# A two-layer transformer kernel: first layer in another order, with four sequences' up and gate products in halves

## The chip, the cores and the metric

The kernel runs on one core of a Trainium2 chip. The metric is the device time of one execution in microseconds. Several executions were timed, and one more was recorded by the hardware profiler.

## What is computed

Eight sequences of 256 tokens by 256 features go through two layers, all in float32. Cut to what matters:

```python
# layer 0, for each sequence (c: conditioning row)
h = rmsnorm(x, norm1_w) * (1 + sc_msa) + sh_msa
q, k, v = h @ qkv_w.T                       # 16 heads of 16
q, k = rope3d(rmsnorm(q)), rope3d(rmsnorm(k))
x = x + g_msa * (softmax(q @ k.T / 4) @ v @ proj_w.T + proj_b)
h2 = rmsnorm(x, norm2_w) * (1 + sc_mlp) + sh_mlp
x = x + g_mlp * ((silu(h2 @ w1.T) * (h2 @ w3.T)) @ w2.T)   # up, gate, down; hidden 682
# layer 1: layernorm, 16 heads of 64, softmax attention, gelu MLP of 1024
```

## The kernel before

Everything is written out by hand: five instruction streams (TensorE or PE, VectorE or DVE, ScalarE or ACT, GpSimd or POOL, and SyncE, SP, which issues the loads), joined by semaphores. Tokens and features stand 128 to a partition tile, so a sequence is two tiles each way.

The order of work is a software pipeline. Each stream runs the same loop over passes `n` from -2 to 17 and, inside a pass, over eighths `u` from 0 to 7. In pass n the attention of sequence n (0 to 7: first layer, 8 to 15: second layer) is at work; `b = n-1` and `d = n-2` are the sequences whose attention is done, `e = n+1` and `f = n+2` those that come. In the first layer a pass holds, for different sequences:

- for f: the normalised tokens are turned (`turned("xnT")`), ACT scales and shifts them (`modulated`), `q_and_k` makes two banks of queries and keys; ACT stores square and copy (`raw_heads`), DVE makes the head norms (`head_sums`, `head_norms`), POOL and DVE the rotation (`cos_part`, `sin_part`, `rotate`), DVE writes them scaled (`scale_heads`), POOL the low part of q (`low_heads`);
- for e: `stack_T` turns queries and keys, `values` makes the value product, `maxima_T` turns the row maxima;
- for n and e: `scores` fills four PSUM banks with scores, DVE reduces them to row maxima (`maxima`), `scores_T` makes the scores again, transposed and less the maximum, ACT takes the exponential (`exps`), `weigh_first` multiplies with the values, DVE normalises (`normalise`);
- for b: the projection (`project_first`, `gate_projected`), the second norm (`norm2_squares` on ACT, `spread2` on POOL), the turned `h2`, and the first of three up/gate pairs; for d: the other two pairs and the down product (`down_first`, `gate_down`).

An up/gate pair is `hidden(m, i)` and `hidden(m, i+1)`: one bank for up, one for gate, each of two tiles of 128 hidden features by 256 tokens, summed over two feature tiles: four float32 products a bank. ACT takes tanh of the up bank (`gate`) and DVE makes the gated product (`swiglu`). PE claims PSUM banks in a ring of six (`claim`): a new claim waits until the claim six back has been read, `free_at` says by whom. So the order of claims decides who waits for whom: a bank of scores is free after `maxima`, a transposed one after `exps`, the bank of the up product after swiglu's first instruction, of the gate product after its second, of the down product after `gate_down`.

The second layer already computes its products in halves: an operand is split into a high part (float32 cast to float32r) and a low part (the rest), and a product becomes three float32r products, high by high, low by high, high by low. Its weights `W_qkv` lie in `w_raw` (24 KB a partition), are cast to `w_high` by ACT from pass 7 on (`high_weights`), and the low parts go to `w_low`, which takes the same memory as `w_raw`. SP loads `W_qkv` right after the modulation of both layers is made.

## Time and profile before

| | us |
|---|---|
| median of 3 runs | 874.25 |
| lowest, highest | 871.66, 875.05 |
| the profiled execution, its own time | 876.7 |
| its span, first to last instruction | 874.9 |
| PE busy | 809.2 |
| DVE busy | 604.9 |
| ACT busy | 458.6 |
| POOL busy | 168.5 |

The span is what the profiler saw between the first and the last instruction; the profiled execution's own time is 1.8 us longer. Passes can be found in the trace by the value product `values(e, 0)`, one in each: 44.02, 74.96, 107.54, 144.90, 183.14, 221.71, 259.90 and 298.10 us, in eighth 2 of passes -1 to 6. A busy PE is not a PE at its peak: matmuls overlap, so prices are read from start to start. A float32 product shows as two records of PE.

### The profile page before, as it was taken

How to read it: one execution, taken by the hardware profiler on the slowest of the kernel's cores; microseconds unless marked ns; L12 is line 12 of the kernel's file. 1: busy time of each engine (PE TensorE's matmuls, PEld its weight loads, DVE VectorE, ACT ScalarE, POOL GpSimd, SP SyncE). 2: the span in 40 equal slices, each digit the busy share in tenths (PEclk: the TensorE clock that was granted, in tenths of full speed). 3: DMA queues.
4: the chain of work that ended last, by engine and by line, in shares of the span. 5: the costliest groups of instructions: out<-in, count | busy, mean ns of one | idle time of the engine just before them, and what ended most of it. 6: DMA issues, size and time to landing. Idle time of an engine off the chain costs nothing.

```text
span 874.9 us, 17556 instructions
## 1 busy us (share of the span) xinstructions
PE 809.2 (92%) x6544; PEld 646.5 (74%) x6544; DVE 604.9 (69%) x1441; ACT 458.6 (52%) x1239; POOL 168.5 (19%) x171
## 2 busy tenths in 40 slices
PE   4658579999999999999999999999999999999998
PEld 1335447677777777878887888888788888888777
DVE  3775867769696856886766677766776677576655
ACT  2226455564644446655553755647557457456432
POOL 1212122232222211100100321211201222112141
PEclk9777799999999999999999999999999999999999
DMA  8350000000000000100000101001000010010011
GB/s 301 118 199 1 1 13 1 20 1 20 2 19 1 19 20 2 67 1 3 18 1 5 69 2 37 1 1 37 1 13 26 1 30 9 1 37 2 1 37 37
DMA packets 12562, 25.74 MB, mean 29 GB/s; under 512 B 2056, under 2 KB 7200, under 8 KB 11968
## 3 DMA queue, kind: packets, MB, share of 16 engines
q1 hardware_dynamic: 12480, 24.63, 8.2%
q8 instruction: 54, 0.88, 0.4%
q14 instruction: 28, 0.23, 0.1%
HBM read 22.46 MB, written 2.16 MB: 28 GB/s over the span
## 4 chain that ended last, share of the span: by engine, by line
PE 85%; DVE 9%; issue 3%; ACT 1%; DMA 1%; SPq 1%; POOL 0%; DVEq 0%; ACTq 0%
PE T L358 10%; PE T L508 9%; PE T L381 7%; PE V L465 7%; PE T L370 7%; PE R L486 6%; PE T L400 5%; PE T L540 4%; PE R L560 4%; PE T L529 4%; PE T L337 4%; DVE nm L1250 2%; PE T L346 2%; PE T L411 2%; PE T L395 2%
## 5 line engine op out<-in xcount | busy, mean ns | idle before, releaser
L1002 ACT ACTIVATE pt<-T,negb 128x256 f32<-128x256 f32 x256 | 118.0, 477 | 18.4 <-DVE negb L1259 18.3
L358 PE MATMUL T<-hx,w_high 128*128 128x256 f32 x512 | 107.3, 292 | 0.0
L1250 DVE TENSOR_REDUCE nm<-T 128x2 f32<-128x512 f32 x128 | 79.4, 683 | 38.4 <-PE T L411 38.2
L1014 ACT COPY osb<-V 128x256 f32<-128x256 f32 x64 | 24.2, 378 | 151.5 <-PE V L465 151.5
L1256 DVE TENSOR_REDUCE negm<-T 128x2 f32<-128x512 f32 x128 | 82.3, 685 | 22.6 <-PE T L370 21.7
L992 ACT ACTIVATE pt<-T 128x512 f32<-128x512 f32 x128 | 66.1, 604 | 59.0 <-PE T L434 59.0
L1284 DVE TENSOR_TENSOR qk<-T,qk 128x512 fp32r<-128x512 f32 x64 | 44.2, 691 | 74.2 <-ACT qk L960 73.9
L508 PE MATMUL T<-h,ffn 128*128 128x256 f32 x384 | 89.8, 388 | 0.4 <-issue 0.4
L358 PEld LDWEIGHTS T<-hx,w_high 128*128 128x128 f32 x512 | 83.7, 190 | 0.3
L508 PEld LDWEIGHTS T<-h,ffn 128*128 128x128 f32 x384 | 72.3, 193 | 11.4 <-issue 0.6
L1268 DVE TENSOR_SCALAR pt<-pt,rinv 128x256 f32<-128x256 f32 x256 | 77.7, 367 | 2.3
L381 PEld LDWEIGHTS T<-ident,pt 128*128 128x128 f32 x512 | 55.6, 142 | 25.0 <-issue 22.7
L358 PE MATMUL T<-hx,w_low 128*128 128x256 f32 x256 | 72.2, 282 | 0.0
L381 PE MATMUL T<-ident,pt 128*128 128x128 f32 x512 | 70.8, 282 | 0.0
L465 PE MATMUL V<-pt,area 128*64 128x256 f32 x512 | 70.1, 395 | 0.0
L370 PE MATMUL T<-qk 64*128 64x256 f32 x768 | 62.5, 295 | 1.6 <-issue 1.6
L370 PEld LDWEIGHTS T<-qk 64*128 64x128 f32 x768 | 49.6, 185 | 17.4 <-issue 13.1
L1275 DVE COPY pt<-T 128x512 f32<-128x512 f32 x64 | 44.0, 688 | 19.6 <-PE T L381 19.5
L918 ACT ACTIVATE h<-T,ab 128x256 f32<-128x256 f32 x64 | 33.1, 574 | 41.4 <-PE T L329 41.4
L1002 ACT ACTIVATION_READ_ACCUMULATOR pt<-T,negb 128x1 f32 x256 | 53.3, 208 | 0.0
L486 PE MATMUL R<-wo,osb 128*128 128x256 f32 x224 | 50.6, 379 | 0.0
L814 POOL TENSOR_TENSOR X<-X,pg 128x512 f32<-128x512 f32 x15 | 19.3, 1288 | 157.9 <-DVE negb L1259 98.9
(179 smaller groups left out, 1717.9 us busy)
## 6 DMA issues: line engine op xcount, KB each, us to landing
g<-gates SPq DMA_DIRECT2D x24, 256.0 KB, 3.3
w_raw<-in_W_qkv SPq DMA_DIRECT2D x1, 3072.0 KB, 10.0
X<-in_x SPq DMA_DIRECT2D x8, 256.0 KB, 10.6
out<-X SPq DMA_DIRECT2D x7, 256.0 KB, 2.3
w_raw<-in_adaT SPq DMA_DIRECT2D x2, 768.0 KB, 6.1
w_raw<-in_W_mod SPq DMA_DIRECT2D x2, 768.0 KB, 9.4
wo<-in_W_out SPq DMA_DIRECT2D x1, 1024.0 KB, 12.1
g<-gates SPq DMA_DIRECT2D x8, 128.0 KB, 3.0
```

The source lines that it names most:

```text
L358: ins = mm(bank[:, q * NTOK:(q + 1) * NTOK], w[:, k, c:c + P], hx[:, n % 2, x, k, :], start=(k + j == 0), stop=(k + j == FT + 1))
L370: ins = mm(banks[hh][0][:, t * NTOK:(t + 1) * NTOK], x[r, 0, t * P:(t + 1) * P], y[r, 1, :], start=(j == 0), stop=(j == 2))
L381: ins = tr(bank[:, kt * NTOK + t * P:kt * NTOK + (t + 1) * P], src[:, t * NTOK + kt * P:t * NTOK + (kt + 1) * P], ident[:, :])
L465: ins = mm(V[64 * hh:64 * hh + 64, 0:NTOK], vf[:, n % 2, kt, 64 * hd:64 * hd + 64], weight_T(hd)[:, kt * NTOK:(kt + 1) * NTOK], start=(kt ...
L486: ins = mm(R[:, t * D:(t + 1) * D], osb[:, o_tile(n, k), t * P:(t + 1) * P], wo[1][:, k, :], start=(k == 0), stop=(k == KO[1] - 1))
L508: ins = mm(bank[:, j * NTOK:(j + 1) * NTOK], (w1[0], w3)[i % 2][:, k, c:c + P], h2[:, k, :], start=(k == 0), stop=(k == FT - 1))
L992: a.activation(prob(n, 2 * u + hh), bank[:, :], ACT.Exp, scale=SCALE[0]).then_inc(ex_ok.sem, 1)
L1002: ins = a.activation(weight(n, 2 * u + hh)[:, c], bank[:, c], ACT.Exp, bias=negb[:, u % 2, hh, t:t + 1], scale=SCALE[1], accum_out=rsum[:, ...
L1250: v.tensor_reduce(nm[:, u // 4, :, col], bank[:, :].rearrange("p (t k) -> p t k", t=TT), AX.X, ALU.max, negate=True).then_inc(max_ok.sem, 1)
L1256: ins = v.tensor_reduce(negm[:, hh, :], bank[:, :].rearrange("p (t k) -> p t k", t=TT), AX.X, ALU.max, negate=True)
L1268: ins = v.tensor_scalar(x, x, rinv1[:, u % 2, hh, t:t + 1], None, ALU.mult)
L1284: v.tensor_tensor(low.rearrange("p q c -> p (q c)"), bank_of("q1", n, u)[:, :], high.bitcast(F32).rearrange("p q c -> p (q c)"), ALU.subtr ...
```

## The change

Two things are done together.

1. **Halves.** For sequences 0 to 3 (`HALVED = 4`) the up and gate products take three float32r products each. The weights' high and low parts (`up_high`, `up_low`) lie in the memory of `w_low`, so of `w_raw`; ACT casts them in pass 0 (`high_up_first`, six pieces), DVE subtracts (`low_up_first`, six pieces). For each of the four sequences DVE halves `h2` into `h2f` (`halve_first`), which lies over `osb`. SP loads `W_qkv` only at its pass 6, after the last swiglu of sequence 3.
2. **Order.** In the first layer `turned("xnT")` goes ahead of the projection and the scores of eighth 3, `q_and_k` and `raw_heads` from eighth 4 to 3, the third up/gate pair with its `gate` and `swiglu` from eighth 3 to 4 and 5, `maxima_T(e, 0)` behind the down product; on DVE `head_sums` and `head_norms` from eighth 5 to 4, `sin_part` and `rotate` from 6 to 5, both `scale_heads` to eighth 6 (they stood in 7 and in 0 of the next pass), `swiglu(b, 0)` ahead of `normalise(n, 0)`; on POOL both `low_heads` to eighth 6, and `cos_part` waits for `head_norms`.

The diff, cut (the moved calls are shown for PE and DVE; ACT and POOL follow them):

```diff
+HALVED = 4
...
+        halves = w_low[:, :, :].rearrange("p k n -> p (k n)")
+        up_high, up_low = halves[:, 0:3072], halves[:, 3072:6144]
+        up_at = {(0, 1): [0, 1, 2], (0, 3): [3, 4, 5]}
+        up_low_at = {(0, 3): [0, 1, 2], (0, 6): [3, 4, 5]}
...
             def hidden(n, i):
                 pe.wait_ge(ffn_in[0], 16 * 3)
                 pe.wait_ge(h2_ok.sem, h2_ok.at(n, 2))
+                if n < HALVED:
+                    pe.wait_ge(fl_ok, 6)
+                    pe.wait_ge(h2fl_ok, n + 1)
...
+                        if n < HALVED:
+                            for x, (w, y) in enumerate([(up_high, 0), (up_low, 0), (up_high, 1)]):
+                                ins = mm(bank[:, j * NTOK:(j + 1) * NTOK], w[:, at:at + P], h2f[:, y, k, :], start=(k + x == 0), stop=(k + x == FT + 1))
+                        else:
+                            ins = mm(bank[:, j * NTOK:(j + 1) * NTOK], ffn[:, at:at + P], h2[:, k, :], start=(k == 0), stop=(k == FT - 1))
...
-            sp.wait_ge(mod_ab, 2)
-            sp.dma_start(wqkv[1][:, :, :], ins["W_qkv"].rearrange("p (k n) -> p k n", k=FT)).then_inc(wqkv_in[1], 16)
...
             for n in range(1, PASSES + 2):
+                if n == HALVED + 2:
+                    sp.wait_ge(mod_ab, 2)
+                    sp.wait_ge(a_ok.sem, a_ok.at(HALVED - 1, 3))
+                    sp.dma_start(wqkv[1][:, :, :], ins["W_qkv"].rearrange("p (k n) -> p k n", k=FT)).then_inc(wqkv_in[1], 16)
...
-                    if u == 0:
-                        for m in first(e):
-                            low_heads(m, 1)
-                    if u == 7:
+                    if u == 6:
                         for m in first(f):
                             low_heads(m, 0)
+                            low_heads(m, 1)
...
+                        for m in first(f):
+                            pool.wait_ge(hr_ok.sem, hr_ok.at(m, 2))
+                            cos_part(m, 0)
+                            cos_part(m, 1)
...
+            def high_up_first(i):
+                act.wait_ge(ffn_in[0], 16 * 3)
+                act.wait_ge(mod_ab, 2)
+                a.copy(up_high[:, 512 * i:512 * i + 512], ffn[:, 512 * i:512 * i + 512]).then_inc(fh_ok, 1)
...
+            def low_up_first(i):
+                dve.wait_ge(fh_ok, i + 1)
+                c = slice(512 * i, 512 * i + 512)
+                v.tensor_tensor(up_low[:, c], ffn[:, c], up_high[:, c].bitcast(F32), ALU.subtract).then_inc(fl_ok, 1)
+
+            def halve_first(n):
+
+                dve.wait_ge(h2_ok.sem, h2_ok.at(n, 2))
+                v.tensor_copy(h2f[:, 0, :, :], h2[:, :, :]).then_inc(h2fh_ok, 1)
+                dve.wait_ge(h2fh_ok, n + 1)
+                v.tensor_tensor(h2f[:, 1, :, :], h2[:, :, :], h2f[:, 0, :, :].bitcast(F32), ALU.subtract).then_inc(h2fl_ok, 1)
...
+                    if u == 5 and n < NB:
+                        for m in first(d):
+                            swiglu(m, 2)
                     for m, w in unit_at(n, u + 5):
                         for m in first(m):
                             if u % 2:
                                 maxima(m, w)
                                 maxima(m, w + 1)
...
-                    if u == 6:
+                    if u == 5:
                         for m in first(f):
                             sin_part(m, 0)
                             rotate(m, 0)
                             sin_part(m, 1)
                             rotate(m, 1)
+                    if u == 6:
+                        for m in first(f):
+                            scale_heads(m, 0)
+                            scale_heads(m, 1)
+                        for m in first(b):
+                            if m < HALVED:
+                                halve_first(m)
                         for m in first(d):
                             if n != SEAM:
                                 gate_down(m)
                     if u == 7:
+                        for m in first(b):
+                            swiglu(m, 0)
                         for m in first(n):
                             if m < SEAM:
                                 normalise(m, 0)
-                        for m in first(f):
-                            scale_heads(m, 0)
-                        for m in first(b):
-                            swiglu(m, 0)
```

What the tables of numbers and the moved calls do to the streams shows best in their order. **PE**, pass 2 from the value product of sequence 3 to the scores of eighth 5, before (`turned` is L329, `project_first` L475, `scores` L411, `hidden` L508, `scores_T` L429 and L434, `q_and_k` L337):

```order
L395 MATMUL T<-w_first,h 128x256 x4
L475 MATMUL T<-wo,osb 128x256 x4
L411 MATMUL T<-qk_odd 128x256 x16
L329 MATMUL T<-ident,xn 128x128 x4
L508 MATMUL T<-h,ffn 128x256 x8
L429 MATMUL T<-nmT,sel 128x512 x4
L434 MATMUL T<-qk_even 128x256 x16
L337 MATMUL T<-w_first,h 128x512 x4
L411 MATMUL T<-qk_odd 128x256 x16
```

and now (`turned` L335, `project_first` L481, `scores` L417, `q_and_k` L343, `scores_T` L435 and L440, `hidden` L520):

```order
L401 MATMUL T<-w_first,h 128x256 x4
L335 MATMUL T<-ident,xn 128x128 x4
L481 MATMUL T<-wo,osb 128x256 x4
L417 MATMUL T<-qk_odd 128x256 x16
L343 MATMUL T<-w_first,h 128x512 x4
L435 MATMUL T<-nmT,sel 128x512 x4
L440 MATMUL T<-qk_even 128x256 x16
L520 MATMUL T<-h2f,w_low 128x256 x24
L417 MATMUL T<-qk_odd 128x256 x16
```

The up/gate pair and `q_and_k` have changed places around `scores_T`, and the pair is 24 products where it was 8.

**DVE**, pass 2, from `gate_down` (L1430) behind the rotation to the maxima of the next pass's eighth 1, before (`normalise` L1372 to L1380, `scale_heads` L1358 to L1361, `swiglu` L1435 and L1439, `maxima` L1250):

```order
L1430 TENSOR_TENSOR dg<-T,g 128x512
L1250 TENSOR_REDUCE nm<-T 128x2 x4
L1372 STREAM_TRANSPOSE vt<-V 128x512
L1376 RECIPROCAL rinv<-vt 128x16
L1378 TENSOR_TENSOR vd<-vt,rinv 128x256
L1380 STREAM_TRANSPOSE osb<-vd 128x256
L1358 TENSOR_TENSOR area<-area,hr 128x512
L1360 TENSOR_TENSOR area<-area,hr 128x16x16
L1361 TENSOR_TENSOR qfull<-area,hr 128x256
L1435 SCALAR_TENSOR_TENSOR t<-th,T 128x512
L1439 SCALAR_TENSOR_TENSOR hact<-T,t 128x512
```

and now, from the second `scale_heads` on (L1388 to L1391; `halve_first` L1313 and L1315, `gate_down` L1460, `maxima` L1268, `swiglu` L1465 and L1469, `normalise` L1402 to L1410):

```order
L1388 TENSOR_TENSOR area<-area,hr 128x512
L1390 TENSOR_TENSOR area<-area,hr 128x16x16
L1391 TENSOR_TENSOR qfull<-area,hr 128x256
L1313 CAST h2f<-h 128x512
L1315 TENSOR_TENSOR h2f<-h,h2f 128x512
L1460 TENSOR_TENSOR dg<-T,g 128x512
L1268 TENSOR_REDUCE nm<-T 128x2 x4
L1465 SCALAR_TENSOR_TENSOR t<-th,T 128x512
L1469 SCALAR_TENSOR_TENSOR hact<-T,t 128x512
L1402 STREAM_TRANSPOSE vt<-V 128x512
```

`scale_heads` and the new halving stand ahead of `gate_down` and the maxima of eighth 7; behind these maxima swiglu comes first.

## Rows read from the trace of the kernel before

**Rows 1.** The page, busy time of each engine.
```profile
PE 809.2 (92%) x6544; PEld 646.5 (74%) x6544; DVE 604.9 (69%) x1441; ACT 458.6 (52%) x1239; POOL 168.5 (19%) x171
```

**Rows 2.** The page, the chain that ended last, by engine.
```profile
PE 85%; DVE 9%; issue 3%; ACT 1%; DMA 1%; SPq 1%; POOL 0%; DVEq 0%; ACTq 0%
```

**Rows 3.** Busy time by stretch: us, each engine's busy us (instructions), PE clock, DMA.
```profile
44.02:74.96 30.94, 18.73 (x153) 13.87 (x153) 21.57 (x55) 12.23 (x28) 5.30 (x6) 0.67 0.35 141
...
144.90:183.14 38.24, 37.15 (x333) 27.70 (x333) 29.39 (x62) 20.36 (x48) 9.61 (x11) 1.00 0.03 12
183.14:221.71 38.57, 37.14 (x333) 27.70 (x333) 29.49 (x62) 20.37 (x48) 9.61 (x11) 1.00 0.04 11
```

**Rows 4.** PE's waits from 44 to 144.9: us in total, times, longest.
```profile
PE T L429 <- DVE nm L1250: 20.4, 7, 6.2
```

**Rows 5.** Waits from 144.9 to 298, same columns.
```profile
PE T L411 <- ACT pt L992: 3.0, 3, 1.0
```

**Rows 6.** PE in order of time: start us, us, line, operation.
```profile
160.32 0.51 PE L429 MATMUL T<-nmT,sel 32*128 32x512 f32 x4
...
168.09 3.72 PE L508 MATMUL T<-h,ffn 128*128 128x256 f32 x16
171.75 0.50 PE L429 MATMUL T<-nmT,sel 32*128 32x512 f32 x4
...
172.65 1.93 PE L451 MATMUL R<-pt,vz 128*32 128x256 f32 x32
...
516.08 0.28 PE L560 MATMUL R<-w_high,hact_high 128*128 128x256 f32 x1
...
518.96 0.60 PE L329 MATMUL T<-ident,xn 128*128 128x128 f32 x4
```

**Rows 7.** DVE in order of time, second layer.
```profile
470.22 0.43 DVE L1301 CAST h2x<-h 128x512 fp32r<-128x512 f32 x1
470.68 0.69 DVE L1303 TENSOR_TENSOR h2x<-h,h2x 128x512 fp32r<-128x512 f32 x1
```

**Rows 8.** ACT: the squares' group (page), then order of time in pass 2.
```profile
L924 ACT ACTIVATE xn<-X 128x256 f32<-128x256 f32 x32 | 13.1, 421 | 0.0
154.25 2.06 ACT L992 ACTIVATE pt<-T 128x512 f32<-128x512 f32 x4 [1.24 <-PE T L434]
156.18 0.63 ACT L950 ACTIVATE sq<-T 128x512 f32<-128x512 f32 x1
156.67 0.61 ACT L952 COPY area<-T 128x512 f32<-128x512 f32 x1
```

**Rows 9.** DVE, then PE, around the scores of eighth 1.
```profile
174.66 0.69 DVE L1439 SCALAR_TENSOR_TENSOR hact<-T,t 128x512 f32<-128x512 f32 x1
...
175.59 0.74 PE L411 MATMUL T<-qk_odd 32*128 32x256 f32 x16 [1.01 <-ACT pt L992]
```

**Rows 10.** DVE, then PE, at the first scores_T of sequence 1.
```profile
94.50 2.48 DVE L1250 TENSOR_REDUCE nm<-T 128x2 f32<-128x512 f32 x4
...
95.93 0.80 PE L429 MATMUL T<-nmT,sel 32*128 32x512 f32 x4 [5.44 <-DVE nm L1250]
```

**Rows 11.** DVE in pass 2: head_sums, sin_part, gate_down.
```profile
161.03 1.27 DVE L1318 TENSOR_REDUCE hss<-sq 128x32 f32<-128x512 f32 x2
...
165.31 0.62 DVE L1342 TENSOR_TENSOR m<-area,cs 128x192 f32<-128x192 f32 x2
...
167.79 0.69 DVE L1430 TENSOR_TENSOR dg<-T,g 128x512 f32<-128x512 f32 x1
```

**Rows 12.** The page's DMA issues (us to landing), and w_raw's readers: ns min/median/max, starts.
```profile
w_raw<-in_W_qkv SPq DMA_DIRECT2D x1, 3072.0 KB, 10.0
...
L964 ACT CAST w_high<-w_raw x12: 606/641/701, 325.2 to 367.0; 128x512 fp32r<-128x512 f32 x12
```

**Rows 13.** DVE in pass 2: scale_heads' first instruction, twice.
```profile
172.64 0.65 DVE L1358 TENSOR_TENSOR area<-area,hr 128x512 f32<-128x512 f32 x1
...
175.27 1.28 DVE L1358 TENSOR_TENSOR area<-area,hr 128x512 f32<-128x512 f32 x1
```

More of the change, by code:

```diff
@@ L200, in build @@
         dnr_full = sem("dnr_full")
+        fh_ok, fl_ok, h2fh_ok, h2fl_ok = sem("fh_ok"), sem("fl_ok"), sem("h2fh_ok"), sem("h2fl_ok")
         pl_ok, dl_ok, yl_ok = sem("pl_ok"), sem("dl_ok"), sem("yl_ok")
@@ L507, in hidden @@
                     for k in range(FT):
[L508 removed]
+                        at = 1536 * (i % 2) + FF0P * k + c
+                        if n < HALVED:
[3 more added lines that the diff above has]
+                            ins = mm(bank[:, j * NTOK:(j + 1) * NTOK], ffn[:, at:at + P], h2[:, k, :], start=(k == 0), stop=(k == FT - 1))
                 ins.then_inc(full, 1)
@@ L669, in _ @@
                     if u == 3:
-                        for m in coming(n):
+                        for m in second(e):
                             if m != NB:
                                 turned("xnT", m, xn, xn_ok)
-                        for m in first(d):
-                            if n < NB:
-                                hidden(m, 4)
-                                hidden(m, 5)
-                    if u == 4 and n >= NB:
+                        for m in first(f):
+                            q_and_k(m, 0)
+                            q_and_k(m, 1)
+                    if u == 4:
                         for m in first(d):
@@ L704, in _ @@
                                 down_first(m)
+                        for m in first(e):
+                            maxima_T(m, 0)
                     if u == 7:
@@ L858, in _ @@
                             after_maxima(m, w)
-                    if u == 0:
-                        for m in first(e):
-                            low_heads(m, 1)
-                    if u == 7:
+                    if u == 6:
                         for m in first(f):
                             low_heads(m, 0)
+                            low_heads(m, 1)
                     if u == 0:
@@ L882, in _ @@
                             spread1(NB)
+                        for m in first(f):
+                            pool.wait_ge(hr_ok.sem, hr_ok.at(m, 2))
+                            cos_part(m, 0)
+                            cos_part(m, 1)
                         for m in second(b):
                             spread2(m)
-                        for m in first(f):
-                            cos_part(m, 0)
-                            cos_part(m, 1)
                     if u == 6:
@@ L1073, in _ @@
                             keep_values(m, 0)
+                        for m in first(f):
+                            modulated(m, "xnT", h[:, m % 2, :, :], h_ok, 0)
                     if u == 0:
@@ L1085, in _ @@
                     if u == 3:
-                        for m in coming(n):
+                        for m in second(e):
                             if m != NB:
                                 modulated(m, "xnT", h[:, m % 2, :, :], h_ok, 0)
-                        for m in first(d):
-                            if n < NB:
-                                gate(m, 2)
-                    if u == 4 and n >= NB:
-                        for m in first(d):
-                            gate(m, 2)
-                    if u == 4:
                         for m in first(f):
@@ L1098, in _ @@
                             raw_heads(m, 1)
+                    if u == 4:
+                        for m in first(d):
+                            gate(m, 2)
                     if u == 5:
@@ L1117, in _ @@
                                 gelu(m, i)
+                    for i in up_at.get((n, u), []):
+                        high_up_first(i)
                     for i in high_at.get((n, u), []):
@@ L1508, in _ @@
                             gate_projected(m)
+                    if u == 5 and n < NB:
+                        for m in first(d):
+                            swiglu(m, 2)
                     for m, w in unit_at(n, u + 5):
@@ L1514, in _ @@
                     if u == 0:
-                        for m in first(e):
-                            scale_heads(m, 1)
                         for m in second(e):
@@ L1548, in _ @@
                             tables()
-                    if u == 3 and n < NB:
-                        for m in first(d):
-                            swiglu(m, 2)
                     if u == 3 and n == -1:
@@ L1570, in _ @@
                             rotate(m, 1)
+                    if u == 6:
+                        for m in first(f):
+                            scale_heads(m, 0)
[3 more added lines that the diff above has]
+                                halve_first(m)
                         for m in first(d):
@@ L1574, in _ @@
                     if u == 7:
+                        for m in first(b):
+                            swiglu(m, 0)
                         for m in first(n):
@@ L1577, in _ @@
                                 normalise(m, 0)
-                        for m in first(f):
-                            scale_heads(m, 0)
-                        for m in first(b):
-                            swiglu(m, 0)
+                    for i in up_low_at.get((n, u), []):
+                        low_up_first(i)
                     for i in low_at.get((n, u), []):
```

18 lines of the change are left out of this document (7 added, 11 removed).

## The prediction

> **What bounds the kernel now.** I read the page first, then the chain of waits, then the stretches cut at the passes, then PE's waits, and at the end the instructions in order of time. The page shows PE busy for 92% of the span [rows 1], and the chain that ended last is PE for 85% and DVE for 9% [rows 2]: a microsecond off PE's own work is worth a microsecond, wherever nobody else ends later. The table by pass shows where that holds. From 144.90 us on, a first-layer pass of 38.2 us has 37.15 us of PE, at the full clock; from 44.02 to 144.90 us the pipeline fills in three passes, of which the first, 30.9 us, has 18.7 us of PE and a mean clock of 0.67 [rows 3]. There PE waits for the row maxima on DVE, 20.4 us in seven waits [rows 4]. In the full passes one wait of 1.0 us is left per pass, before the score products of eighth 1 [rows 5]. The second layer, from about 340 us to the end, is not touched; I leave it at nothing.
>
> **The halves.** One up/gate pair (two tiles, 8 products in float32) starts at 168.09 and the next work at 171.75: 3.66 us [rows 6]. Each product shows as two records of PE, so 16. In halves a pair is 24 products in float32r. The second layer's down product runs just 24 of this form back to back, the first at 516.08, what follows at 518.96: 2.88 us [rows 6]. So a pair saves 0.78 us; a sequence has three, four sequences have twelve: 9.4 us of PE. Ten of them lie in full passes, two in the fill. A full pass with three such pairs has 37.15 - 2.3 = 34.8 us of PE.
> A rule beside it: the Trainium skill (FP8 and Floating Point Precision, TensorE Precision Notes) gives true FP32 four passes through the array. By that count alone three products for one would save a quarter of 3.66 us, 0.92 a pair and 11.0 us in all; the rows give 0.79 of the price, not 0.75, and the rows go into the sum.
>
> **What the halves cost elsewhere.** Per sequence DVE casts and subtracts a 128x512 tile; the same two in the second layer start at 470.22 and end at 471.37, 1.1 us [rows 7]. Once, in pass 0, ACT makes six copies of 128x512 (0.61 us by the copy of raw_heads [rows 8]) and DVE six subtractions (0.69 us, 0.6 apart), 3.5 us each. DVE is busy for 29.4 of 38.2 us in a full pass [rows 3], so it has room in sum; what counts is where these lie in its queue.
>
> **The order, in a full pass.** (1) What goes: the wait of eighth 1. DVE's second swiglu instruction of the pair 0 starts at 174.66, ends at 175.35, and PE starts at 175.59 [rows 9]; the view names ACT, but it had long been done. In the new order swiglu(b,0) comes right behind the maxima of eighth 7 and not behind normalise and scale_heads. About -1.0 us a pass.
> (2) What is late next. With the pair now behind scores_T of eighth 4, PE has 0.9 (171.75 to 172.65 [rows 6]) and 2.9 us of work after q_and_k. ACT has the second tile's square and copy (1.0), the squares of x for norm2 (0.9) and four exps (2.06) [rows 8]: 3.9 us and the hops. All four exps are waited for by the scores of eighth 5, since the two hidden banks stand between. Wait: 0.3 us. Then DVE needs tanh (0.5), swiglu (1.4, [rows 9]) and two maxima (1.2, half of 2.48 [rows 10]), 3.2 us with hops, before scores_T of eighth 6; PE covers 0.7 (the scores at 175.59 [rows 9]) and 1.9 (weigh_first at 172.65 [rows 6]). Wait: 0.7 us. Last, DVE has the other two maxima 1.2, sin and rotate 2.5 (165.31 to 167.79 [rows 11]), two scale_heads 1.25 and 1.9, halve_first 1.1 and gate_down 0.6: 8.5 us before PE may start hidden(b,0), both for the halves and for the bank that gate_down frees. PE covers 7.8 (scores_T at 160.32 to hidden at 168.09 [rows 6]) and the 0.7 it has just waited. Wait: 0.1 to 0.3 us. POOL's low_heads run beside scale_heads in this stretch.
> So a pass is 34.8 + 0.3 + 0.7 + 0.2 = 36.0 us against a mean of 38.3. Every small hop that I left out makes it longer, so I take 36.4: -1.9 us for each of the three passes with three pairs of halves from 144.90 on, -5.7 us. The fourth has one pair of halves: -0.8 and half of the old wait, -1.3. The next has none: -0.4. Sum -7.4 us.
> (3) SP: the 3 MB of W_qkv now wait for a_ok of sequence 3, which I estimate at 275 us, with the gate loads of two sequences behind them; they landed 10 us after issue [rows 12]. The first reader is ACT at 325.2 [rows 12]. 40 us of cover: nothing. POOL: low_heads no longer stands ahead of the next pass's spread1, and cos_part now waits for head_norms and starts some 3 us later than its input; rotate follows it by four maxima (2.5 us). Nothing, but with no reserve.
>
> **The fill.** Here DVE's queue is the path, as 95.93 shows: scores_T starts behind the maxima at 94.50, and PE has stood for 5.44 us [rows 10]. I lay the new order out by hand with the same prices. In pass -1 head_sums and head_norms (4.3 us, 161.03 to 165.31 [rows 11]) now come ahead of the maxima of eighth 5, and behind modulation_T: first scores_T +2.8 us. In pass 0 the six subtractions (3.6) and ACT's copies ahead of the exps (1.8) come on top, and scale_heads leaves the later stretch: +5 us at scores_T of sequence 1, +4.2 at the pass's end. In pass 1 normalise and scale_heads no longer stand before the maxima of eighth 1, the two halved pairs give 1.6, and PE waits 3 us for exps where a full pass has a hidden pair: +1.3 us at 144.9. Bounds: if the chains overlap as well as in a full pass, -2; if nothing is caught up, +5. I take +1.3, since the stretches named are all rows of DVE.
>
> **Sum:** -7.4 + 1.3 = -6.1 us. The profiled execution was 876.7 us with a span of 874.9, 2.4 above the median of 874.25: it becomes 870.6, and the median **868.2 us**.
>
> **Rivals.** (A) *Everything is covered.* The waits of (2) vanish because PE's share between them is elastic: a pass is 34.8 us, -3.4 for three, -2.0 and -1.0 for the other two, fill 0: -13 us, 861 us. For it: PE is 97% busy in these passes. Against: the three sums of (2) are within 0.8 us of each other, so PE must end first in some.
> (B) *DVE takes PE's place.* From head_sums to normalise DVE works almost without a gap, about 21 us by the prices above. If hops and blocked instructions add 1.5 us there, a pass stays at 38: -0.3 each, the fill +1.3 to +3: 874 to 876 us. A row for it: scale_heads' first instruction takes 0.65 us at 172.64 and 1.28 at 175.27, beside POOL's add_down [rows 13]. With three more such collisions a pass (0.6 each) the whole gain is gone. The Trainium skill (SBUF — State Buffer, Who interferes with whom) says that VectorE with two SBUF inputs and a GpSimd instruction that reads SBUF exclude each other for the whole instruction; these rows agree, and halve_first's subtraction, rotate and scale_heads are all of this kind.
> (C) *Slower: the fill isn't caught up.* The place is pass 0: six subtractions and head_norms ahead of the maxima that release scores_T. PE stands for over 5 us there, its clock stays at the lower level of 1.2 GHz (0.67 in [rows 3] is a mix of the two), and the work there, 18.7 us in the pass shown, runs up to 4 us longer over two passes. +5 at the end of pass 0, +4 by the clock, -2 at best from full passes as in (B): 880 us. It decides when pass 0 and 1 together lose over 8 us.
> (D) *The first layer's gain is lost at the seam.* hidden(5,4) and its swiglu come an eighth later in pass 7, where the second layer's weights are cast. At most the 1.4 us of a swiglu, inside the ranges.
>
> **Chances.** Forecast (-3.5 to -9 us): 0.55. (A): 0.12. (B): 0.24. (C): 0.09. What measurement can tell from no change is about 0.5%, 4.4 us, so faster means below 869.9. Of the forecast 0.46 lies below it, with (A) that is 0.58; the rest of it and most of (B) are the same, 0.33; (C) 0.09. The range leaves out half of (A) and all of (C): 863 to 875.
>
> **What would show it.** In the profile after: 24 products of `h2f,w_low` in 2.9 us, twelve times; full passes of 36 to 37 us between the value products; no 1.0 us wait before the scores of eighth 1, and in its place waits of 0.3 to 0.8 before those of eighth 5 and scores_T of eighth 6; the fourth value product some 1 us later than 144.9; the casts of W_qkv without a wait. I'm wrong if full passes are over 37.5 us (B), or if the fill ends after 148 us (C), or if hidden(b,0) waits over 1 us for h2fl_ok each pass.

## The result and the profile after

The change makes the kernel slower by 3.6 us: 877.95 us (median of 17 runs, 875.89 to 880.02) against 874.38 us for the kernel before, in as many runs, a ratio of 1.0042 with a 95% interval of 1.0031 to 1.0052. The forecast was 868.2, its range ended at 875. The profiled execution took 877.41 us, with a span of 875.6 at a mean clock of 0.965; that of before took 876.7. So the profiles show 0.7 us of the 3.6: the profiled execution of before lies 2.3 us above its median, that of the change 0.5 below.

The page after, busy time and then the chain that ended last:

```profile
PE 801.6 (92%) x6640; PEld 646.4 (74%) x6640; DVE 618.8 (71%) x1455; ACT 461.2 (53%) x1245; POOL 171.5 (20%) x171
...
PE 83%; DVE 9%; issue 3%; ACT 3%; DMA 1%; SPq 0%; POOL 0%; DVEq 0%; ACTq 0%
```

PE works 7.6 us less than before [rows 1], so the halves do give PE time back. The time is longer all the same, with 14 us more on DVE. Where it went, as far as the profiles show it, stands in the stretches between the value products, which lie at 43.67, 77.09, 111.34, 149.09, 186.32, 223.88, 261.12 and 298.34 us (columns as in [rows 3]):

```profile
43.67:77.09 33.42, 18.05 (x154) 13.59 (x153) 21.03 (x55) 13.04 (x31) 5.24 (x6) 0.65 0.10 36
77.09:111.34 34.25, 23.64 (x249) 15.04 (x249) 27.94 (x59) 16.70 (x38) 6.88 (x7) 0.79 0.01 2
111.34:149.09 37.75, 29.44 (x308) 22.57 (x309) 29.25 (x61) 19.57 (x47) 8.84 (x10) 0.91 0.03 8
149.09:186.32 37.23, 35.33 (x356) 27.68 (x357) 31.02 (x64) 20.17 (x48) 10.15 (x11) 1.00 0.05 12
186.32:223.88 37.56, 35.34 (x356) 27.69 (x357) 31.08 (x64) 20.17 (x48) 10.15 (x11) 1.00 0.04 12
...
261.12:298.34 37.22, 36.50 (x340) 27.75 (x341) 29.85 (x62) 18.59 (x42) 9.26 (x9) 1.00 0.27 96
```

The three passes of the fill took 105.4 us where before took 100.9 (33.4, 34.3, 37.8 against 30.9, 32.6, 37.4). The four full passes gained 1.0 us each, 4.0 in all, not 7. At the eighth value product the new kernel is 0.2 us behind, though it started 0.35 ahead. PE's busy time in a full pass fell from 37.15 [rows 3] to 35.33, but 1.9 us of the pass is now without PE work. PE's waits between 149 and 298 us, total, times, longest:

```profile
PE T L520 <- DVE dg L1460: 3.6, 3, 1.2
PE T L435 <- DVE nm L1268: 2.7, 4, 0.9
```

The wait of [rows 5] is gone, and two new ones stand in its place: 0.6 to 0.9 us before the turned maxima of eighth 6 (L435, the first product of `scores_T`), and 1.2 us before the first halved product (L520). Both in pass 3 on PE, then what DVE does ahead of the second (start, us, line, operation):

```profile
202.30 0.51 PE L435 MATMUL T<-nmT,sel 32*128 32x512 f32 x4 [0.92 <-DVE nm L1268]
...
211.13 3.10 PE L520 MATMUL T<-h2f,w_low 128*128 128x256 f32 x24 [1.19 <-DVE dg L1460]
```

```profile
208.49 0.41 DVE L1391 TENSOR_TENSOR qfull<-area,hr 128x256 f32<-128x256 f32 x1
208.83 0.41 DVE L1313 CAST h2f<-h 128x512 fp32r<-128x512 f32 x1
209.28 1.11 DVE L1315 TENSOR_TENSOR h2f<-h,h2f 128x512 fp32r<-128x512 f32 x1
210.31 0.68 DVE L1460 TENSOR_TENSOR dg<-T,g 128x512 f32<-128x512 f32 x1
```

PE could start on the turned maxima at 202.3, and `gate_down` (L1460) starts at 210.31, eight microseconds of DVE work later without a gap; PE starts its pair at 211.13. The subtraction of the halving, 0.69 us in the second layer [rows 7], takes 1.11 here, while POOL runs a `low_heads` from 208.98 to 209.83.

Of the waits in the fill, four show what the change did there, PE in order of time:

```profile
58.98 0.69 PE L425 MATMUL T<-ident,nm 128*128 128x128 f32 x2 [6.87 <-DVE nm L1268]
...
88.47 1.23 PE L417 MATMUL T<-qk_odd 32*128 32x256 f32 x16 [2.88 <-ACT pt L1010]
...
101.51 0.80 PE L435 MATMUL T<-nmT,sel 32*128 32x512 f32 x4 [4.16 <-DVE nm L1268]
...
134.06 5.36 PE L520 MATMUL T<-h2f,w_low 128*128 128x256 f32 x24 [4.55 <-DVE h2f L1315]
```

The first is the head norms ahead of the maxima (a wait of 2.63 before). The second is ACT, which makes three copies of weights before the exps. The third ends behind DVE's subtractions, three of them here; it is no longer than before's 5.44 at the same place [rows 10], but counted from the first value product it ends 5.9 us later:

```profile
97.75 2.41 DVE L1308 TENSOR_TENSOR w_low<-ffn,w_low 128x512 fp32r<-128x512 f32 x3
100.08 2.47 DVE L1268 TENSOR_REDUCE nm<-T 128x2 f32<-128x512 f32 x4
```

The fourth is the first halved pair of sequence 0, in pass 1. It waits 4.55 us for its tile to be halved, and then runs at the lower of the clock's two levels for most of its time, 5.36 us where the same pair takes 3.10 in a full pass.

A sum of PE's idle time does not find the loss of pass 0. It is 10.6 us in the change (34.25 less 23.64) and 10.5 before, and what grew by 1.6 us is PE's own work, at a mean clock of 0.79 instead of 0.83. Before's pass 0:

```profile
74.96:107.54 32.58, 22.08 (x249) 14.91 (x249) 23.05 (x53) 15.20 (x35) 6.56 (x7) 0.83 0.01 2
```

PE waits for DVE's queue at the end of this stretch either way, so slower PE work ahead of such a wait only fills it; the lateness has to be read from the queue that PE waits for.

### The profile page after: what moved, and what is told of

Read it like the earlier page. It is cut to its first block, busy times and chain, and to the rows that moved or that the text cites. A ratio compares the mean times of both kernels' runs of the same rounds, so it can differ in the third digit from the quotient of the medians.

```text
span 875.6 us, 17806 instructions
## 1 busy us (share of the span) xinstructions
PE 801.6 (92%) x6640; PEld 646.4 (74%) x6640; DVE 618.8 (71%) x1455; ACT 461.2 (53%) x1245; POOL 171.5 (20%) x171
## 4 chain that ended last, share of the span: by engine, by line
PE 83%; DVE 9%; issue 3%; ACT 3%; DMA 1%; SPq 0%; POOL 0%; DVEq 0%; ACTq 0%
PE T L364 10%; PE T L387 7%; PE V L471 7%; PE T L376 7%; PE R L492 6%; PE T L406 5%; PE T L522 4%; PE T L554 4%; PE R L574 4%; PE T L343 4%; PE T L543 4%; PE T L520 3%; PE T L352 2%; PE T L417 2%; PE R L457 2%
## 5 line engine op out<-in xcount | busy, mean ns | idle before, releaser
L1268 DVE TENSOR_REDUCE nm<-T 128x2 f32<-128x512 f32 x128 | 79.4, 684 | 17.1 <-PE T L417 16.9
L364 PEld LDWEIGHTS T<-hx,w_low 128*128 128x128 f32 x256 | 48.9, 191 | 0.0
L520 PE MATMUL T<-h2f,w_low 128*128 128x256 f32 x288 | 39.7, 297 | 8.1 <-DVE h2f L1315 4.5
```

What stands on the lines that cost most here:

```text
L364: ins = mm(bank[:, q * NTOK:(q + 1) * NTOK], w[:, k, c:c + P], hx[:, n % 2, x, k, :], start=(k + j == 0), stop=(k + j == FT + 1))
L520: ins = mm(bank[:, j * NTOK:(j + 1) * NTOK], w[:, at:at + P], h2f[:, y, k, :], start=(k + x == 0), stop=(k + x == FT + 1))
L1268: v.tensor_reduce(nm[:, u // 4, :, col], bank[:, :].rearrange("p (t k) -> p t k", t=TT), AX.X, ALU.max, negate=True).then_inc(max_ok.sem, 1)
```

## The experiments

My theory after the result: DVE's chain of maxima, rotation, two scales, halving and gate takes back in a full pass what the halves give, and in the fill the head norms and the weights' pieces stand ahead of what PE waits for. Its rivals: that the order gives and the halves take, or that the order is neutral and the work on the halves is the loss. Each part of the change was run alone, then repairs, one by one and together, and three further steps from there.

### The order without the halves

```diff
-HALVED = 4
+HALVED = 0
...
-        up_at = {(0, 1): [0, 1, 2], (0, 3): [3, 4, 5]}
-        up_low_at = {(0, 3): [0, 1, 2], (0, 6): [3, 4, 5]}
+        up_at = {}
+        up_low_at = {}
```

With it the load of `W_qkv` goes back to where before has it.

> The new order on every engine, but no product of halves: hidden(n, 0..3) of the first four sequences stay fp32, no copies and subtractions of W1 and W3, W_qkv loaded where it was before. Theory (chain on DVE): the order alone costs in the fill (head norms ahead of maxima) and in the full passes. Each full pass of before took 38.2 us by the starts of the value product, after's 37.2 with two pairs of halves in it (sequence's first and second pair, saving about 0.6 us each, no more), so without the halves I expect about 38.2 + 0.2 in a full pass (between 37.8 and 38.6), the fill about 2 us longer than before's, and the whole 877 to 880 us. Rival (the order gives, the halves take): the full passes are under 37.4 us here too and the whole under 873 us. Rival (order neutral): the whole within 1 us of before, the fill's loss all due to the copies and subtractions.

874.54 us, a ratio to before of 0.9999 (0.9986 to 1.0011): my numbers for it were wrong, and the first rival is right on the passes, though not on the whole. Its full passes:

```profile
143.19:180.40 37.21, 37.02 (x333) 27.74 (x333) 29.82 (x62) 20.12 (x48) 9.97 (x11) 1.00 0.05 12
```

37.2 us with 37.0 of PE and no wait at all. So the whole gain of a full pass, 1.0 us, is the order's, by the wait it removes; the halves, which take 1.7 us off PE in these passes, give nothing there. The fill of this kernel is 33.4, 32.8 and 33.8 us: the first pass has the loss of 2.5, and the third is 3.5 us shorter than before's. Up to the fourth value product it is 0.9 us faster than before and 5.4 faster than the change. The halves' cost is thus 5.4 us of the fill, and 3.4 in the medians.

Why the medians show less of it, and why this kernel is no faster than before, stands behind the first layer. At the eighth value product it is 5.3 us ahead of before, counted from the first; from there on it takes 580.0 us where before takes 576.8 and the change 577.2. In pass 6 it has a wait of 1.52 us where before has one of 1.25, the mean clock is 0.79 over the 8 us right behind it (1.00 in the change), and 0.83 from 820 to 840 us (0.91 before, 1.00 in the change).

The wait of 1.2 us before `hidden(b, 0)` is gone here. How much room DVE's chain has shows in pass 2 (PE, DVE, PE):

```profile
158.83 0.51 PE L435 MATMUL T<-nmT,sel 32*128 32x512 f32 x4
...
165.62 0.69 DVE L1458 TENSOR_TENSOR dg<-T,g 128x512 f32<-128x512 f32 x1 [0.19 <-PE T L554]
...
166.45 3.69 PE L522 MATMUL T<-h,ffn 128*128 128x256 f32 x16
```

From the turned maxima to `hidden(b, 0)` PE takes 7.6 us, all of it work; in the change 8.8, and no pair lies in between, so the halves shorten nothing of PE there. On DVE `gate_down` stood 0.2 us for the down product; in the change `halve_first` takes 1.5 us just ahead of it (208.83 to 210.31). 1.5 less 0.2 is about the wait of 1.2. The other wait, 0.6 before the turned maxima, has a pair of halves ahead of it, 0.6 us shorter than in float32; but from the start of that pair to the turned maxima both kernels take 6.4 us (158.36 to 164.74 in the change, 152.46 to 158.83 here), since what DVE does in between is the same. So two thirds of what the halves lose in a full pass is their own work on DVE, and a third is PE coming earlier to the same chain.

### The halves without the order

```diff
                             rotate(m, 1)
+                        for m in first(b):
+                            if m < HALVED:
+                                halve_first(m)
                         for m in first(d):
                             if n != SEAM:
                                 gate_down(m)
```

> The order of before, with the halves: weights' copies and subtractions as in the change, the tile's halves made just before the gate of the down projection (its eighth 6), W_qkv loaded late. Theory (chain on DVE): three hidden pairs of each of four sequences, here four (hidden 0 to 3 is two pairs) save 0.6 us each where nothing else ends the wait; but the two halves' operations of 0.4 and 0.7 us stand on DVE in the eighth where PE waits for DVE, so 0.6 to 1.2 of the gain of a full pass comes back: passes of 37.3 to 37.9 us, the fill 1 to 3 us longer than before's for the weights, the whole 872 to 876 us. Rival (order is what gives): passes stay at 38.2 and the whole is 876 or more. Rival (halves cost nothing on DVE): passes at 36.9 to 37.1 and the whole at 870 or less.

878.52 us, 1.0044 (1.0032 to 1.0056). The first rival comes nearest: a full pass took 38.5, a little more than before's 38.2, so the halves alone gain nothing, where my theory had half of their gain left. PE's row for it, and the three waits that fill the pass:

```profile
147.50:186.02 38.52, 35.46 (x356) 27.65 (x357) 30.41 (x64) 20.37 (x48) 9.64 (x11) 1.00 0.05 12
```

```profile
171.20 3.10 PE L519 MATMUL T<-h2f,w_low 128*128 128x256 f32 x24 [1.03 <-DVE h2f L1319]
178.64 0.74 PE L416 MATMUL T<-qk_odd 32*128 32x256 f32 x16 [1.57 <-DVE t L1469]
182.83 0.50 PE L434 MATMUL T<-nmT,sel 32*128 32x512 f32 x4 [0.39 <-DVE nm L1272]
```

35.46 and 2.99 of waits are 38.45. In either order PE has 1.7 us less work, and stands 1.7 to 2.0 us longer. The fill takes 104.1 us, 3.2 more than before's. Alone, the order gives 0.2 us and the halves cost 3.8; together they cost 3.6.

### The fill in the old order, the weights' halves earlier

```diff
+TURN = 1        # passes before this one: the order of before
-        up_at = {(0, 1): [0, 1, 2], (0, 3): [3, 4, 5]}
-        up_low_at = {(0, 3): [0, 1, 2], (0, 6): [3, 4, 5]}
+        up_at = {(-1, 5): [0, 1, 2], (-1, 7): [3, 4, 5]}
+        up_low_at = {(0, 1): [0, 1, 2], (0, 3): [3, 4, 5]}
```

> The change, with passes -2 to 0 in the order of before (the head norms behind the maxima, the turned tiles behind), and the weights' copies on ACT in eighths 5 and 7 of pass -1, their subtractions on DVE in eighths 1 and 3 of pass 0. Theory: of the change's loss of 4.2 us up to the first full pass, 2 to 4 us come back; the full passes stay at 37.2 us; the whole 874 to 876 us. Rival (the fill's loss is the work on the halves itself): the fill stays 3.5 to 5 us behind before's, the whole 877 to 878 us.

871.67 us, 0.9956 (0.9941 to 0.9971): better than expected. The first two passes are before's again (31.1 and 32.7), the full ones unchanged at 37.2; up to the fourth value product it takes 100.7 us, 4.7 less than the change. Two things were changed at once here; the next run tells one of them apart. The runs' clock is 0.965 to 0.970, that of the change 0.963 to 0.971, mostly 0.967 and below.

### Only the weights' halves earlier

The change, with the copies as in the last diff and the subtractions in eighths 0 and 1 of pass 0.

> The change, and of it only the copies and subtractions of W1 and W3 moved: the copies into eighths 5 and 7 of pass -1 on ACT, the subtractions into eighths 0 and 1 of pass 0 on DVE. In the change pass 0 took 34.25 us against 32.78 in the same order without halves, and ACT's copies stood ahead of the exps there (wait of 2.9 on PE), DVE's subtractions ahead of the maxima. Theory (the copies' and subtractions' place costs 1.5 us in pass 0): 1 to 1.5 us come back there, pass 1 keeps its wait of over 4 us before the first halved pair, the whole 876 to 877 us. Rival (they are in the way wherever they stand, or pass 1 then loses more): within 0.5 us of the change's 878.

874.47 us, 1.0005 (0.9991 to 1.0019): 3.5 below the change, twice what I expected. Pass 0 took 30.9 us instead of 34.3, with a clock of 0.88 instead of 0.79, and pass 1 kept its wait of 4.54. The maxima that release `scores_T` of sequence 1 on DVE:

```profile
96.47 2.47 DVE L1268 TENSOR_REDUCE nm<-T 128x2 f32<-128x512 f32 x4
```

They start 19.95 us behind the value product (76.52); in the change 22.99 behind it (100.08 less 77.09). These 3.0 us are on DVE's queue: 2.3 by the three subtractions just ahead of the maxima, 0.7 because the scores before came late, behind ACT's copies. So nearly all of the 3.3 us is the pieces' place. My estimate of 1.5 came from the order without halves, whose pass 0 took 32.8 us. At `scores_T` of sequence 1 that kernel is 2.6 us ahead of the change, and then loses 1.2 of it, at a mean clock of 0.73 over the rest of the pass, against 0.82 in the change.

### Only one scale back in the next pass

```diff
                     if u == 0:
+                        for m in first(e):
+                            scale_heads(m, 1)
...
                     if u == 6:
                         for m in first(f):
                             scale_heads(m, 0)
-                            scale_heads(m, 1)
```

> The change, and of it only the second scale operation of the heads (and its low part on POOL) put back into the first eighth of the next pass. In the change a full pass took 37.2 us: 35.4 of PE's work and two waits, 0.6 before the turned maxima and 1.2 before the first hidden product. Theory (that wait of 1.2 is DVE's chain maxima, sine, rotation, two scales, halving, gate): it goes, the full passes take 36.0 us, four of them give 4.7 us, and pass 1's wait for the halved tile shrinks from 4.6 to about 3: the whole 871.5 to 873.5 us. Rival (it is something else on that path, or the scale only moves the wait): passes at 36.8 or more, the whole over 875.

871.85 us, 0.9971 (0.9956 to 0.9986), as the theory has it. The wait before the first halved pair is gone from the full passes, and that of pass 1 is 2.76 instead of 4.55:

```profile
145.62:181.68 36.06, 35.35 (x356) 27.76 (x357) 30.44 (x64) 20.27 (x48) 9.77 (x11) 1.00 0.04 13
```

DVE's chain behind the maxima took 1.2 us of the halves' gain back: of 1.8 us in waits, 1.2 went with one `scale_heads`. The 0.6 before the turned maxima is still there.

### Both repairs, with and without the halves

> As the one before, and in every pass the second of the two scale operations of the heads on DVE, with its low part on POOL, goes back to the first eighth of the next pass, where before has it. Theory (the wait of 1.2 us before the first hidden product is for the chain maxima, sine part, rotation, two scales, halving, gate on DVE): taking one scale of 1.2 us out of it takes that wait away and each full pass comes to 36.0 to 36.4 us; the whole 869 to 872 us. Rival (something else ends late next, or the second scale holds up the maxima of the next eighth): passes at 37.0 or more and the whole no better than the one before, 874 to 876.

> The kernel of the run called both, without halves: fp32 products, no copies or subtractions of W1 and W3, W_qkv loaded early. So it is before with passes 1 to 7 in the new order alone. Theory (order and halves are worth what each takes off the path): full passes are PE's own 37.2 us without a wait, as with the whole new order and no halves; the fill's first two passes as before's; the whole 871 to 873 us, 3 to 5 above both. Rival (the halves give nothing in any order): the same time as both, 868 us.

With the halves 867.86 us, 0.9912 (0.9891 to 0.9933); without them 868.33, 0.9930 (0.9912 to 0.9949). The passes of the first are what the theory asked for, its time is 1.1 us below the range; the second is 2.7 us below its own. The full passes are as expected, with the halves and without:

```profile
141.03:177.08 36.05, 35.35 (x356) 27.76 (x357) 30.44 (x64) 20.26 (x48) 9.79 (x11) 1.00 0.04 13
```

```profile
140.30:177.50 37.20, 37.01 (x332) 27.75 (x333) 29.10 (x62) 20.15 (x48) 9.61 (x11) 1.00 0.04 12
```

1.15 us a pass, and yet 0.5 in the medians. So both were run again, side by side.

> The kernel of the run called both, once more, beside the one without halves on the same chip. By the stretches between the value products both is 2.4 us ahead at the start of pass 6, yet their medians (867.9 and 868.3, of six runs each on two chips) differ by 0.5. Theory A (a difference in the profiles' half-clock stretches hides it): 867.5, and 1 to 3 us below the one without halves. Theory B (what the halves give is lost to the clock in every run): within 0.7 us of it.

> The kernel of the run called both_no_halves, once more. Theory A: 868.5 to 870.5 us, 1 to 3 above both. Theory B: 867.5 to 868.5, and within 0.7 us of both.

866.55 us, 0.9911 (0.9892 to 0.9929), and 868.45 us, 0.9931 (0.9913 to 0.9949). Over twelve runs each the medians are 866.9 and 868.5. The halves are worth about 1.6 us in a good order (1.3 by the means, with a 95% interval of some 0.5 to 2.1, an estimate from the 24 times): theory A, towards its lower end. The larger part is the order's: without halves this kernel is 6.0 us below before in the same comparison (868.45 against 874.47), where the whole new order gave nothing. In the stretches the halves are 3.1 us ahead at the eighth value product (243.3 us from the first, against 246.3), and the rest of the span takes 2.7 us longer. The profile shows where: right behind a wait of 1.52 us that both have in pass 6 (it ends at 291.8 and at 295.4), and near the end of the second layer. The stretches of the kernel with halves, then of the one without:

```profile
292.00:300.00 8.00, 8.00 (x76) 6.08 (x79) 4.48 (x12) 4.17 (x11) 1.62 (x3) 0.79 0.01 3
...
810.00:830.00 20.00, 17.03 (x125) 13.86 (x122) 13.05 (x32) 8.05 (x25) 4.54 (x4) 0.83 0.13 41
```

```profile
295.00:303.00 8.00, 7.64 (x96) 5.73 (x100) 6.16 (x15) 4.26 (x11) 1.92 (x4) 1.00 0.01 3
...
810.00:830.00 20.00, 17.03 (x134) 13.57 (x133) 15.41 (x37) 8.04 (x25) 4.17 (x4) 0.91 0.11 40
```

Behind the wait both run fp32 products without halves, and in the second layer the two kernels are the same, shifted by less than 1 us; yet the clock differs, 0.79 against 1.00 and 0.83 against 0.91. The other profile of each kernel shows the same (0.79 and 1.00 behind the wait, 0.83 and 0.91). The halves are not needed for it. Eleven of the profiles have this wait of 1.5 us in pass 6. Four have a mean clock of 0.79 over the 8 us behind it (it ends at 291.8, 292.6, 297.2 and 297.9 us), and the last of these is the order without halves; seven have 1.00 (293.5, 294.0, 295.0, 295.4, 299.1, 300.2 and 304.2 us). So coming earlier does not decide it either. What decides, no run tells.

### DVE's swiglu between the maxima

```diff
-                    if u == 5 and n < NB:
+                    if (n, u) == (NB - 1, 5):
                         for m in first(d):
                             swiglu(m, 2)
                     for m, w in unit_at(n, u + 5):
                         for m in first(m):
                             if u % 2:
                                 maxima(m, w)
+                                if u == 5 and n < NB - 1:
+                                    for k in first(d):
+                                        swiglu(k, 2)
                                 maxima(m, w + 1)
```

> As both, and on DVE in eighth 5 the pair's swiglu stands between the first and the second two maxima, no longer ahead of all four. In both a full pass has one wait left on PE, 0.59 us before the turned maxima (0.92 in one of them), and PE's work is 35.46. Theory (the wait is for swiglu's 1.4 us ahead of the maxima on DVE, whose banks are full 1.1 us before they start): the wait goes, and passes of sequences with halves take 35.5 us, four of them 2.4 us: the whole 865 to 866.5 us. Rival (the scores' second bank or the norms end last, or the down product then waits for hact): passes stay at 36.0 or above, the whole 868.

869.00 us, 0.9942 (0.9923 to 0.9961): worse than the kernel it was made from. The passes took 36.56 us instead of 36.05, since the wait grew from 0.59 to 1.10. DVE, then PE:

```profile
154.80 0.68 DVE L1487 SCALAR_TENSOR_TENSOR t<-th,T 128x512 f32<-128x512 f32 x1
155.58 0.69 DVE L1491 SCALAR_TENSOR_TENSOR hact<-T,t 128x512 f32<-128x512 f32 x1
156.19 1.28 DVE L1290 TENSOR_REDUCE nm<-T 128x2 f32<-128x512 f32 x2
```

```profile
156.48 0.50 PE L445 MATMUL T<-nmT,sel 32*128 32x512 f32 x4 [1.10 <-DVE t L1487]
```

The maxima were early now (done at 154.9), but the next products also need PSUM banks, which the kernel hands out in a fixed turn, and the ones due are those that swiglu reads. The view names swiglu's first instruction, but PE starts 0.2 us behind the end of its second. The two orders wait for different things that end half a microsecond apart.

### Five sequences in halves

```diff
-HALVED = 4
+HALVED = 5
```

> As swiglu_between, with five sequences in halves instead of four, and so W_qkv loaded one pass later. Theory: three more pairs of halves, 0.6 us each, in a pass without waits: 1.8 us less than swiglu_between, if the load still lands before ACT's first cast of it; the room there was estimated at 40 us, a pass is 37. Rival (the load comes late): a wait of ACT for W_qkv, and the second layer's weights or the seam lose up to 5 us, so the time is equal or worse.

873.08 us, 0.9986 (0.9972 to 0.9999), 4 us worse than the kernel above: the rival. `W_qkv` was issued at 309.6 and landed 11.5 us later; ACT waited 5.6 us for it, and PE behind ACT:

```profile
322.83 3.42 PE L532 MATMUL T<-h,ffn 128*128 128x256 f32 x8 [4.30 <-ACT h L950]
```

A second pass of room is not there: of the change's 40 us (issued at 285.2, first read at 325.5) the load itself takes 11.5 here, and a pass is 37.

### The last pair of sequence 4 back in eighth 3

```diff
-                    if u == 4:
+                    if u == (3 if n == SEAM - 1 else 4):
                         for m in first(d):
                             hidden(m, 4)
                             hidden(m, 5)
```

On ACT the pair's `gate` moves in the same way.

> As both, and in pass 6 the last pair of sequence 4 and its gate stand again in eighth 3, where before has them. In the new order the q and k products that took that place are missing in pass 6, since no first-layer sequence is left to prepare: PE waits 1.52 us before the turned maxima, and in three of the profiles a half-clock stretch follows at once, in which that pair took 5.4 us instead of 3.7. Theory: the wait goes (-1.5), and where the half-clock stretch comes with it, 1.7 more: the whole 864.5 to 866.5 us. Rival (the pair was cover for the exps behind it, as in before, where scores waited 1.25 us there): the wait only changes its place, the whole 867 to 868.5 us.

866.10 us, 0.9904 (0.9885 to 0.9922), the fastest of all kernels here, by 0.5 us over the one it was made from on the same chip. The wait of 1.52 us in pass 6 became one of 1.25 before the scores, as the rival said; the half-clock stretch that followed it is not in this profile (288 to 296 us at 1.00). Six runs don't separate 866.1 from 866.6.

## Why the prediction was wrong

**The full passes.** Predicted 36.4 us, measured 37.2 to 37.6. Term by term:

| term of the prediction | predicted, us | measured, us |
|---|---|---|
| three pairs in halves | -2.3 | -1.8 (37.15 to 35.33) |
| wait of eighth 1 gone | -1.0 | -1.0 |
| new wait for exps, scores of eighth 5 | 0.3 | none |
| new wait before the turned maxima | 0.7 | 0.6 to 0.9 |
| new wait before `hidden(b, 0)` | 0.1 to 0.3 | 1.2 |
| reserve for small hops | 0.4 | about 0.1 |

Two terms failed. The pair was priced by the second layer's 24 products, 2.88 us from start to next start [rows 6]; here the same count takes 3.03 (211.13 to 214.16), so a pair saves 0.6 and not 0.78. What makes the difference I did not try. The other is the heavier one: against DVE's 8.5 us I set PE's cover of 7.8 "and the 0.7 it has just waited". But DVE's chain begins at the maxima that PE had waited for, so that wait lay ahead of both and could cover nothing. 0.7 us of the 1.2 is that, and 0.4 the subtraction at 1.11 us instead of 0.69. The Trainium skill (SBUF — State Buffer, Who interferes with whom) says that a VectorE instruction with two SBUF inputs contends with a GpSimd one that reads SBUF. That the halving's subtraction is of this kind I had written under rival B and left out of the sum; the rows of the profile after agree with it (1.11 us beside `low_heads`; of the two `scale_heads`, the second instruction took 0.42 us with POOL idle and 0.95 beside the other `low_heads`).

**The halves and the order.** The prediction gave 2.3 of the 3.3 us that go in a full pass to the halves. The runs show the opposite: the order's 1.0 us is all there is, and the halves' 1.7 to 1.8 us of PE time come back as 1.8 us of waiting for DVE. In the order without halves PE has no wait and DVE's chain only 0.2 us in hand before `hidden(b, 0)`: the halving's 1.5 us there make 1.2 of the waits, and PE's earlier arrival at the turned maxima the other 0.6. The 0.6 follows from the pair ahead of it; that the other 1.2 come to just what the two other pairs save is a coincidence, as far as these rows show. That the sums of the three stretches lie within 0.8 us of each other, as the text under rival A said, should have warned me.

**The fill.** The first two passes were right, counted from the first value product: +2.8 at the first `scores_T` (measured +2.5), +5 at that of sequence 1 (+5.9), +4.2 at the end of pass 0 (+4.2). Pass 1 was to give 2.9 back, 1.6 of it by the two halved pairs. The order without halves gave back 3.5 by itself, so the direction of that reasoning holds, its size does not; with the halves pass 1 gave nothing, because the sum has no term for sequence 0's own halving. In pass 1 there is no `gate_down` yet to make that product late, and in the float32 form it waits only for `h2`. Now it waits for `halve_first`, which stands behind the rotation and both scales: 4.55 us, the largest single loss in the change, and 2.3 us more as the clock had fallen by then. +1.3 became +4.5.

**W_qkv.** The 40 us of cover and the cost of nothing were right. Rival D came to little: from the eighth value product on, the span has 0.5 us more than before (577.2 against 576.8).

**From the profile to the median.** The profiled execution was to be 870.6 us and took 877.4. Of these 6.8 us the full passes are 3.4, the fill 3.2 and what comes behind the eighth value product 0.5, less the 0.35 by which the first value product came earlier. The median was to be 868.2 and was 877.95, 2.9 us further off: the prediction took before's 2.4 us between profile and median over to the change, whose profile lies 0.5 us below its median.

**The rivals.** What came is between B and C. B's passes (38) were too slow and its fill too mild. C had the subtractions in pass 0 right, which the sum had as well, and its clock in part (0.79 against 0.83 there); but what the sum had not is the loss in pass 1, with the first halved product. C had the right sign and 0.09; its own terms (+5, +4, -2) give 881 and not 880. Of the three signs of being wrong two came, the fill that ends behind 148 us (149.1) and over 1 us before `hidden(b, 0)`; there the profile names `gate_down`, which stands behind the halving.

## What to carry to other kernels

When an engine is relieved in a pass where it is 97% busy, first see how much the next chain has in hand, add to it what the relief itself puts there (here 1.5 us of halving against 0.2 in hand), and count that chain from the event that starts it for both sides: a wait just ended is cover for nothing that starts with it. Work that a new form of an operation needs beforehand (here a cast and a subtraction of its input) belongs into the sum at its first use in the fill too, where nothing hides it. And a relief that gives nothing in one order can give two thirds of its price in another (1.15 of 1.7 us a pass), so test it together with the move that frees the second chain: here one operation moved into the next pass.

## What the runs showed of the hardware

The kernel before has two levels of the mean granted clock, and a time for each. In the first comparison 10 of its 29 runs had a mean granted clock of 0.974 to 0.976 and took 872.6 to 873.9 us, and 19 had 0.968 to 0.970 and took 874.4 to 877.1. The two other comparisons show the same two groups, 2.4 and 3.1 us apart by their medians. None of the change's 17 runs was above 0.971. So a difference of 3 us between two single runs of such a kernel means nothing. And part of the change's loss goes with the clock, of which it never had the higher level; what keeps it from it was not tried. Its median is 2.1 us above that of before's runs at the lower level (875.9) and 4.7 above those at the higher (873.3).

The same pause of PE can bring a half-clock stretch or none. The wait of 1.5 us in pass 6 of the kernel with both repairs is followed by a mean clock of 0.79 over 8 us; the same wait in the same kernel without halves by 1.00, each in both of its profiles. Over all profiles with this wait it is 0.79 in four and 1.00 in seven, and the four that had 0.79 take 220.1 to 220.2 us from the eighth value product to the first gelu down product of the second layer, where the change and four others of the seven take 218.5 (the last two have further waits there). So such a stretch costs 1.6 us.
